# A decoder as one software pipeline: the first sequence of a group enters a step early, and two changes of order

### Which function is being tuned?

```python
x = _layernorm(x + attn0(x))            # "A": 16 heads of 8, softmax + a linear path over segments of 64
x = _layernorm(x + xattn0(x, ctx, mask0))   # "B": cross attention, 120 context rows
x = _layernorm(x + ffn0(x))             # 8 experts 128 -> 352 -> 128, the best two weighed
x = _layernorm(x + attn1(x))            # "agent": one pooled row for each sequence
x = _layernorm(x + xattn1(x, ctx, mask1))   # "E": cross attention
x = _layernorm(x + ffn1(x))             # fp8 product
```

### Which lines change?

ORDER now gives a step to every sequence instead of one to every group. The first sequence of a group enters A (from the second group on), and B (from the second group on), ahead of the other three, in a step that had been empty or between two other groups. The loads go by the step in which a group's last sequence enters. The expert units move up by up to three steps, and T_END falls from 119 to 116. On TensorE the start waits for the first of VectorE's 17 counted set-up operations instead of all; the wait for all of them comes in step 2, and the eight unread products of step 0 go. VectorE scales the query weights before it waits for ScalarE's set-up. In each step the transposes of the queries (`queries_T`) stand before those of oT (`back_oT`).

```diff
-ORDER = [("A", 0, 0), ("B", 0, 5), ("A", 1, 9), ("B", 1, 14), ("A", 2, 18), ("B", 2, 23)] + \
-    [(st, n, 27 + 12 * at + late) for at in range(5) for st, n, late in (("A", 3 + at, 0), ("E", at, 4), ("B", 3 + at, 8))] + \
-    [("E", 5, 87), ("E", 6, 96), ("E", 7, 105)]
-IN = {(st, n): t for st, n, t in ORDER}
+ORDER = [("A", 0, (0, 1, 2, 3)), ("B", 0, (5, 6, 7, 8)), ("A", 1, (4, 9, 10, 11)), ("B", 1, (12, 14, 15, 16)),
+         ("A", 2, (13, 17, 18, 19)), ("B", 2, (20, 22, 23, 24)), ("A", 3, (21, 25, 26, 27)), ("E", 0, (30, 31, 32, 33)),
+         ("B", 3, (28, 34, 35, 36)), ("A", 4, (29, 37, 38, 39))] + \
+    [entry for k in range(1, 5) for t in (25 + 12 * k,) for entry in (
+        ("E", k, (t + 3, t + 4, t + 5, t + 6)), ("B", 3 + k, (t + 7, t + 9, t + 10, t + 11)),
+        ("A", 4 + k, (t + 8, t + 12, t + 13, t + 14))) if entry[:2] != ("A", NG)] + \
+    [("E", 5, (86, 87, 88, 89)), ("E", 6, (95, 96, 97, 98)), ("E", 7, (102, 103, 104, 105))]
+IN = {(st, n): steps[0] for st, n, steps in ORDER}
+LAST = {(st, n): steps[-1] for st, n, steps in ORDER}
...
-HALVES = [[(32 + 12 * at + 2 * unit, False) for unit in range(6)] for at in range(4)]
-UNITS = [[(14, False), (16, False), (18, True), (19, True), (20, True), (21, False)],
-         [(23, False), (25, False), (27, True), (28, True), (29, True), (30, False)]] + HALVES + \
-    [[(80, False), (82, False), (84, False), (86, True), (87, True), (88, True)],
-     [(92, True), (93, True), (94, True), (95, True), (96, True), (97, True)]]
+HALVES = [[(31 + 12 * at + 2 * unit, False) for unit in range(6)] for at in range(4)]
+UNITS = [[(14, False), (16, False), (18, True), (19, True), (20, True), (21, True)],
+         [(22, False), (24, False), (26, True), (27, True), (28, True), (29, True)]] + HALVES + \
+    [[(79, False), (81, False), (83, False), (85, True), (86, True), (87, True)],
+     [(89, True), (90, True), (91, True), (92, True), (93, True), (94, True)]]
...
-                    if n and t == IN["A", n - 1] + 4: load_x_T(n)
-                    if n and t == IN["A", n - 1] + 7: load_x(n)
+                    if n and t == LAST["A", n - 1] + 1: load_x_T(n)
+                    if n and t == LAST["A", n - 1] + 4: load_x(n)
...
-            pe.matmul(pY[:, 0:1], w[:, 12, :], conv[:], start=True, stop=True).then_inc(s_setup_pe, 1)
-            pe.wait_ge(s_setup_dve, N_SETUP)
+            pe.matmul(pA[:, 0:1], w[:, 12, :], conv[:], start=True, stop=True).then_inc(s_setup_pe, 1)
+            pe.wait_ge(s_setup_dve, 1)
             pe.wait_ge(s_setup_pool, 1)
...
+                if t == 2: pe.wait_ge(s_setup_dve, N_SETUP)
                 if g: scores_split(g)
...
+                if h: queries_T(h, g)
                 if v: back_oT(v)
-                if h: queries_T(h, g)
                 misc_product(t, 0)
...
-                if f and not (g or h or v): unread(t, 8)
+                if t and f and not (g or h or v): unread(t, 8)
...
-            dve.wait_ge(s_setup_act, 9)
             rs8 = 1.0 / float(np.sqrt(DH))
             for a in (0, 4, 8):
                 dve.tensor_scalar(w[:, a, :], w[:, a, :], rs8, None, ALU.mult)
             dve.tensor_scalar(bias[:, 0, :], bias[:, 0, :], rs8, None, ALU.mult)
+            dve.wait_ge(s_setup_act, 9)
```

More of the change, by code:

```diff
@@ L92, in slots @@
     found = {}
-    for st, n, t in ORDER:
-        for b in range(NB):
-            found[t + b] = (st, b, n, len(found), len(found) % 12)
+    entries = sorted((t, st, b, n) for st, n, steps in ORDER for b, t in enumerate(steps))
+    for k, (t, st, b, n) in enumerate(entries):
+        found[t] = (st, b, n, k, k % 12)
+    assert len(found) == 3 * NSEQ
     return found
@@ L474, in _ @@
                 for n in range(NG):
-                    if n and t == IN["A", n - 1] + 4: load_x_T(n)
-                    if n and t == IN["A", n - 1] + 7: load_x(n)
-                    if n and t == IN["B", n - 1] + 4: load_ctxB(n)
-                    if t == (IN["E", n - 1] + 5 if n else IN["E", 0] - 8): load_E(n)
+                    if n and t == LAST["A", n - 1] + 1: load_x_T(n)
+                    if n and t == LAST["A", n - 1] + 4: load_x(n)
+                    if n and t == LAST["B", n - 1] + 1: load_ctxB(n)
+                    if t == (LAST["E", n - 1] + 2 if n else IN["E", 0] - 8): load_E(n)
                     if t == W[n] + 7: store(n)
@@ L1264, in _ @@
             dve.wait_ge(s_setup_pe, 1)
-            step(dve.tensor_copy(u_col[:], pY[:, 0:1]))
+            step(dve.tensor_copy(u_col[:], pA[:, 0:1]))
             def front_proj(slot):
```

### What did one profiled run look like?

One profiled execution on the slowest core, in us unless ns is written; L12 is line 12 of the kernel. 1 busy time (PEld: TensorE's weight loads), 2 busy tenths in 40 slices (PEclk: granted clock), 3 DMA queues, 4 the chain that ended last, 5 costly groups with the idle time before them and its releaser, 6 DMA issues. The chain is left out here.

```text
span 1479.4 us, 36148 instructions
## 1 busy us (share of the span) xinstructions
PE 1272.7 (86%) x13718; PEld 870.8 (59%) x13718; DVE 1027.4 (69%) x2536; ACT 774.3 (52%) x1428; POOL 676.1 (46%) x1243
## 2 busy tenths in 40 slices
PE   3887989989999889899899989999889998898774
PEld 1454556656666666566566665566556666666442
DVE  2566676776678687877778786877778767657463
ACT  1445646655665556655565555565565455434241
POOL 3554333434553356433754356433654554453432
PEclk8799989999999999999999999999999999899876
DMA  5100000100000000010000000010000000100100
GB/s 150 48 9 8 9 15 2 35 1 16 1 10 15 21 8 9 9 36 8 1 16 15 22 8 9 9 35 8 2 9 8 22 2 8 28 1 2 35 8 8
DMA packets 43290, 24.65 MB, mean 17 GB/s; under 512 B 23408, under 2 KB 42992, under 8 KB 43120
## 3 DMA queue, kind: packets, MB, share of 16 engines
q1 hardware_dynamic: 40704, 21.43, 5.6%
q10 hardware_dynamic: 2416, 0.91, 0.2%
HBM read 20.24 MB, written 2.10 MB: 15 GB/s over the span
## 5 line engine op out<-in xcount | busy, mean ns | idle before, releaser
L929 ACT ACTIVATE P<-pR 120x512 f32<-120x512 f32 (+1 forms) x384 | 208.4, 594 | 231.4 <-PE pR L601 230.9
L1299 DVE TENSOR_REDUCE smax<-sc 128x8 f32<-128x960 f32 (+1 forms) x192 | 224.8, 1171 | 4.1 <-DVE dcol L1502 0.4
L706 PE MATMUL pY<-w,ffn_buf 128*128 128x128 f32 (+1 forms) x1536 | 212.8, 282 | 11.6 <-DVE ffn_buf L1450 11.5
L1289 DVE TENSOR_TENSOR sc<-pR,mask 128x480 f32<-128x480 f32 x256 | 155.6, 649 | 78.8 <-issue 39.6
L706 PEld LDWEIGHTS pY<-w,ffn_buf 128*128 128x128 f32 (+1 forms) x1536 | 190.0, 193 | 24.8 <-issue 17.2
L1122 POOL TENSOR_TENSOR rstd<-ve,half 128x1 f32<-128x1 f32 x96 | 53.7, 559 | 325.0 <-DVE ve L1374 324.9
L1059 POOL TENSOR_SCALAR split<-qk 128x128 f16<-128x128 f32 (+1 forms) x288 | 89.2, 333 | 177.7 <-ACT vaug L904 119.6
L914 ACT ACTIVATE splitT<-pM 128x1024 f16<-128x1024 f16 x96 | 98.4, 1026 | 75.1 <-PE pM L541 74.9
L1289 DVE TENSOR_TENSOR sc<-pR,causal 128x512 f32<-128x512 f32 x128 | 82.1, 682 | 65.5 <-PE pR L570 65.5
L1156 POOL TENSOR_TENSOR acc<-acc,ffn_buf 128x512 f32<-128x512 f32 x64 | 81.3, 1270 | 90.1 <-DVE ffn_buf L1450 88.2
L1462 DVE TENSOR_TENSOR ffn_buf<-pA,ffn_buf 128x512 f32<-128x512 f32 (+1 forms) x122 | 83.7, 686 | 43.4 <-PE pA L734 30.1
(11 more groups left out here) (265 smaller groups left out, 2902.5 us busy)
## 6 DMA issues: line engine op xcount, KB each, us to landing
mask_twice<-in_mask SPq DMA_DIRECT2D x32, 120.0 KB, 3.1
x0T<-in_xT SPq DMA_DIRECT2D x8, 256.0 KB, 2.9
x<-in_x SPq DMA_DIRECT2D x8, 256.0 KB, 2.9
out<-yout SPq DMA_DIRECT2D x8, 256.0 KB, 2.4
ctxBT<-in_ctxT SPq DMA_DIRECT2D x8, 240.0 KB, 2.8
ctxET<-in_ctxT SPq DMA_DIRECT2D x8, 240.0 KB, 3.2
mask<-in_mask SPq DMA_DIRECT2D x8, 240.0 KB, 3.2
ffn_buf<-in_w SPq DMA_DIRECT2D x1, 1408.0 KB, 7.9
```

The source lines that it names most:

```text
L706: last = pe.matmul(pY[:, 128 * b:128 * b + 128], Hh[0:m, c % 4, 128 * b:128 * b + 128], w2[0:m, e, q, :], start=(q == 0 and b == 0), stop= ...
L929: act.activation(P[0:mw(st), j, :, :], bank_of("T", k, j)[0:mw(st), :].rearrange("p (g c) -> p g c", g=NQ), ACT.Exp).then_inc(s_exp, 1)
L1289: dve.tensor_tensor(sc[:, j, :, 0:m], bank_of("S", k, j)[:, 0:NQ * m].rearrange("p (g c) -> p g c", g=NQ), mask.unsqueeze(1).to_broadcast( ...
L1299: dve.tensor_reduce(smax[:, u % 2, js, :], sc[:, js, :, 0:mw(st)], AX.X, ALU.max).then_inc(s_max, 1)
```

### How fast was the old version?

| | before |
|---|---|
| median of 3 runs, us | 1479.29 (1473.92 to 1485.37) |
| profiled execution, us | 1481.18 |
| its span, us | 1479.4 |
| mean granted TensorE clock | 0.956 |
| TensorE busy, us | 1272.7 (86%) |
| VectorE busy, us | 1027.4 (69%) |
| ScalarE busy, us | 774.3 (52%) |
| GpSimd busy, us | 676.1 (46%) |

### What was expected?

TensorE, busy 1272.7 of 1479.4 us, was taken as the bound, with only about 207 us idle to win. The terms 6 + 11 + 5 + 15 + 20 = 57 us gave 1422 us; likeliest 1424, range 1402 to 1448.

### Faster or slower?

The edit cost 1.3% of the run time.

The changed kernel takes 1496.25 us (median of 4 runs, 1494.5 to 1502.19) against 1477.59 us: a ratio of 1.013, 95% interval 1.0097 to 1.0163. It is slower by about 19 us, where 54 us less were forecast.

A forecast was written before the change was run, and what follows sets the result against it.

The forecast's parts named there:

- The change can win only idle time of TensorE; the work stays.: Whole kernel: only TensorE's idle time, about 207 us, can be won; 96 sequences still pass.
- The start, 6 us: Kernel start: TensorE waits for only the first VectorE set-up operation and drops eight idle products; 6 us won.
- The steps, 11 + 5 + 15 us: One step less before first third attention, 11 us; two sequences leave crowded steps, 5; two tail steps go, 15.
- The two steps less ahead of the last group: Tail: steps 100 to 105 took 7.4 us each; two go, 15 us won.
- The 5 us for moving two sequences ahead of the experts: Two sequences move from crowded steps into steps before any expert work, holes return as 81 and 85; 5 us won.
- The order, 20 us: Transposes of the queries fill TensorE's 33.7 us wait ahead of oT; 60% taken as won, 20 us.
- The strongest way to the other side: GpSimd's late shift delays oT, second attention's last gathering stalls; 48 us lost against 37 won, 1490 us; chance of slower 0.02.

### Why was the prediction wrong?

The prediction was 1424 us, 54 us less; the kernel became about 19 us slower (ratio 1.013). The main cause is the new table of steps. It made work of GpSimd, VectorE and a load meet in three places where it hadn't, and more of TensorE's idle time then came as long stops: 15 of 2 us and more against 4 (55 us in all against 21 us), with the same idle time in all (206.3 against 206.7 us). After the stops the granted clock fell to its lower level, so that the same matmuls took 1294.1 us instead of 1272.7 us. With the two changes of order alone, on the old table, the kernel took 1468.47 us, ratio 0.995; the new table alone therefore costs about 1.8%, 27 us, where the prediction had it win 31 us.

- **"The change can win only idle time of TensorE; the work stays."** The work stayed and its time didn't. Nothing in the sum could turn a stop into slower work behind it. One stop of 5.6 us was followed by 13.1 us of matmuls at 0.50 of the full clock. With the fp8 block of groups 1 to 4 two steps later, the middle of the kernel became 8.0 us shorter, and 6.9 us of that were busy time of TensorE, for the same matmuls. The link of stops and clock rests on the traces, stop by stop and kernel by kernel (15 stops at a clock of 0.936, 3 at 0.963); no run changed the clock by itself, and some falls of the clock follow no stop of 2 us.
- **The start, 6 us.** Right, and undersized: the first eviction was 8.7 us earlier. On the old table, with the new start and the new order, the last group's was still 9.6 us earlier.
- **The steps, 11 + 5 + 15 us.** This is the step that failed. I took the length of an empty step as the price of having it. From step 13 to group 2's first expert unit there is one step less, and the stretch takes 280.2 us against 274.2 us: TensorE is busy for 92% of it, and the work of the sequence that filled the step came on top. The two steps less ahead of the last group gave nothing either: 77.2 us for seven steps against 77.8 us for nine. GpSimd stood 11 us there for a mask whose load has to wait for the group before. With that work one step later the stretch took 70.7 us and the kernel 0.9% less. The 5 us for moving two sequences ahead of the experts did not come either. The stretch that they left, with the two new holes, became 11.4 us shorter; but from step 4's eviction of splitT to step 13's, where one more sequence now enters, 17.0 us were lost, and still 9.2 us with the subtraction of the next point cut into pieces.
- **A cost that the sum didn't have: the first sequence of group 1 in step 7, three steps after it enters A.** It brings a VectorE operation on two tiles in SBUF into a step in which GpSimd makes one subtraction of 5.51 us; the operation took 4.17 us instead of 0.18 us, and TensorE stopped for 5.57 us. With the subtraction in eight pieces it took 0.25 us and the stop 1.65 us, and the kernel took 0.5% less, which is barely clear of noise. The two steps from there took 25.5 us (29.7 us in another kernel with the pieces) instead of 35.8 us (30.8 to 32.1 us in three other kernels with the subtraction whole). The Trainium skill, page "SBUF — State Buffer", section "Who interferes with whom", says that a VectorE instruction with two SBUF inputs contends with a GpSimd instruction that reads SBUF, and that the order of issue decides which of the two blocks. The trace agrees: the subtraction had started 1.38 us earlier, and the operation took 4.17 us against 0.18 us, while the operations that read PSUM went on.
- **A second one, in the middle.** The fp8 block moved against the experts and met the end of the agent block and three sequences of A. Three rounds of twelve steps took 510.7 us instead of 502.2 us; with the fp8 block two steps later they took 502.8 us, and the kernel 0.65% less.
- **The order, 20 us.** The wait ahead of oT fell from 33.7 to 15.8 us, as I said, and I booked most of that as time. On the old table the time of three rounds of twelve steps moved only from 502.2 to 500.6 us, since the wait for VectorE's yo behind it rose from 10.4 to 15.5 us. In the changed kernel, putting the old order back cost 0.9%, about 13 us. So the term was oversized, and its worth depends on what stands around it.
- **The strongest way to the other side** was a late shift of GpSimd that would hold up oT by half a microsecond in each of 96 steps, and a stall where the second attention is gathered. The time that it gave, 1490 us, was near; the mechanism was not. The late shift cost one wait of 8.4 us, from the mask, and the gathering 2.4 us.

The Trainium skill, page "TensorE: Matmul & The Clock Gate", section "Part 1: The HAM clock gate", says that "the default state is throttled, and activity releases the throttle". The trace agrees in its direction: behind each of the 15 stops the next 4 us ran at 0.50 to 0.66 of the full clock, though in other kernels of this case a few such stops were followed by the full clock.

What stays open: the three edits (the subtraction of step 7 in pieces, the last group's mask one step later, the fp8 block two steps later) together gave back 1.1%, about 17 of the 27 us. Part of the rest is the same blocking at GpSimd's other subtraction, in step 3 (a stop of 5.9 us in one execution, and not in every one); for about 10 us I have no experiment. One place where they may lie is the nine steps ahead of step 96 (97 before), in which the last group's experts run: 900 matmuls in both kernels, 119.0 us instead of 111.8 us, with stops of 2.4 and 3.5 us, and still 117.7 us with all three edits. No run changed anything there.

### What carries over to other kernels?

Before a step is struck out of a software pipeline, ask what the engines do in it: where TensorE is busy for over 90% the step is not idle, and where it is idle the fixed work of other engines and loads (a mask that must be loaded, a weight split) may need the distance. Look at waits by length and not only by sum; the same 206 us of idle time cost more with 15 long stops in it than with 4, and the clock was at its lower level behind them. A long GpSimd operation on SBUF beside a tight VectorE chain can be cut into pieces, so that VectorE gets its turn in between: here that cut a stop of 5.57 us to 1.65 us, for 0.5% of the time.

### What did the runs show of the hardware that I had not expected?

- Eight GpSimd subtractions of 352 elements took 6.57 us against 5.51 us for one of 2816, and let a VectorE operation on two SBUF tiles through in 0.25 us instead of 4.17 us.
- A GpSimd cast of 2816 elements (2.54 us) held up a VectorE operation with one full SBUF input and two scalars from SBUF as well: 2.58 us instead of 0.35 us.
- Stops of 2.0 to 2.9 us sufficed, in most places, for the clock to be at or near the lower level just behind them. Not everywhere: the 4 us behind stops of 2.0 and 2.1 us in the kernel with all three edits, and behind one of 2.93 us with the subtraction in pieces, ran at the full clock.
- The same kernel's time and its mean clock go together from execution to execution: with all three edits 1469.4 us at a clock of 0.966 and 1488.5 us at 0.945.
